# Attention sums: weighted one-hots from VectorE in place of weighted rows from ScalarE

**Profiler page.** How to read it: one execution, slowest core, us unless ns; L and a number is a source line. 1 busy time by engine, 2 the same in 40 slices (tenths; PEclk the granted TensorE clock), 3 DMA queues, 4 the chain that set the end, 5 groups by cost and what they waited for, 6 DMA issues and landing times. The chain is left out here.

```text
span 18425.6 us, 333194 instructions
## 1 busy us (share of the span) xinstructions
PE 11107.7 (60%) x72558; PEld 8517.1 (46%) x72559; DVE 10298.3 (56%) x36116; ACT 4431.5 (24%) x11901; POOL 9072.4 (49%) x10038
## 2 busy tenths in 40 slices
PE   6555555555553666666597466664466776667886
PEld 5333333333332555555486344442234665336776
DVE  9555555555552233333485577675246555887776
ACT  0111111111110222222211244002520112556665
POOL 0565665656653455555676344554620344553332
PEclk9766766766765666666555565775555555557988
DMA  9522222222213222222431599775664677785554
GB/s 376 222 65 62 65 64 64 65 62 65 65 62 72 51 59 58 58 58 58 73 68 42 117 312 309 233 223 163 207 198 120 217 240 232 264 265 186 180 178 144
DMA packets 2144345, 2589.93 MB, mean 141 GB/s; under 512 B 892241, under 2 KB 1761818, under 8 KB 2144194
## 3 DMA queue, kind: packets, MB, share of 16 engines
q1 hardware_dynamic: 1749158, 1741.66, 32.7%
q0 software_dynamic: 353792, 655.17, 11.2%
q10 hardware_dynamic: 41244, 191.56, 2.7%
HBM read 1738.44 MB, written 848.86 MB: 140 GB/s over the span
## 5 line engine op out<-in xcount | busy, mean ns | idle before, releaser
L566 POOL DMA_INDIRECT edges_by_dst<-rec,pos x1568 | 1542.2, 984 | 2014.4 <-DVE rec L501 1510.7
L989 POOL DMA_INDIRECT sc_rows<-src_table,sc_idx x1664 | 1586.0, 953 | 1421.2 <-DVE sc_tp L1087 742.0
L566 POOL DMA_INDIRECT edges_by_cell<-rec,pos x1568 | 1550.5, 989 | 525.3 <-issue 522.9
L1757 PE MATMUL ex_rows<-table,ex_oh 128*128 x6528 | 1134.3, 347 | 978.4 <-DVE ex_stage L1733 295.2
L1039 PE MATMUL sc_loc<-dst_table,sc_ohT 128*128 x3328 | 772.8, 405 | 1070.0 <-ACT sc_ohT L1005 1021.7
L1757 PEld LDWEIGHTS ex_rows<-table,ex_oh 128*128 128x128 bf16 x6528 | 770.2, 133 | 1342.2 <-issue 1297.6
L1845 PE MATMUL gs_part<-gs_rows,gs_oh 128*128 128x192 bf16 x6528 | 1011.9, 317 | 515.2 <-issue 208.5
L2253 PE MATMUL at_part<-cell_edge_term,key_in_block 128*66 128x128 f32 x8704 | 1174.0, 296 | 245.2 <-issue 198.3
L1098 DVE TENSOR_TENSOR sc_qk<-sc_loc,sc_kv 128x256 f32<-128x256 f32 x416 | 176.6, 425 | 1918.4 <-ACT sc_kv L1018 1345.2
L530 DVE SCALAR_TENSOR_TENSOR junk<-rowb,keycol,earlier 128x128 f32<-128x128 f32 (+1 forms) x3136 | 1149.3, 414 | 153.4 <-issue 149.5
L2253 PEld LDWEIGHTS at_part<-cell_edge_term,key_in_block 128*66 128x66 f32 x8704 | 1080.5, 152 | 318.5 <-issue 309.0
(11 more groups left out here) (402 smaller groups left out, 26689.7 us busy)
## 6 DMA issues: line engine op xcount, KB each, us to landing
ex_keys<-src_key_rows SPq DMA_DIRECT2D x1632, 128.0 KB
gs_rows<-dst_rows_by_src SPq DMA_DIRECT2D x1088, 192.0 KB
rowb<-sort_key_rows SPq DMA_DIRECT2D x392, 512.0 KB
ex_keys<-dst_key_rows SPq DMA_DIRECT2D x1088, 128.0 KB
dst_rows_by_src<-patY ACTq DMA_DIRECT2D x1, 104448.0 KB
rows_by_src<-ex_stage SPq DMA_DIRECT2D x544, 192.0 KB
scored_dst_rows_by_src<-patZ ACTq DMA_DIRECT2D x1, 71808.0 KB
scored_rows_by_src<-ex_stage SPq DMA_DIRECT2D x544, 132.0 KB
```

Of the source, the lines that this page charges most:

```text
L566: nc.gpsimd.indirect_dma_start(out=out, out_offset=bass.IndirectOffsetOnAxis(ap=pos[:, u, k, j:j + 1], axis=0), in_=row, in_offset=None).t ...
L989: nc.gpsimd.indirect_dma_start(out=rows[:, u, j, :], out_offset=None, in_=tabS, in_offset=bass.IndirectOffsetOnAxis(ap=idx[:, u, j:j + 1], ...
L1757: m = nc.tensor.matmul(rows[k][u % deep][r // 2][:, r % 2, 0:W], oh[k][:, u % deep, r * P:(r + 1) * P], t3[:, bass.ds(held[k][u], 1), :].r ...
```

**Starting point.**

| what | us |
|---|---|
| time before, median of 3 (18435.0 to 18460.02) | 18447.63 |
| the profiled execution's own time | 18427.33 |
| its span | 18425.6 |
| TensorE matmuls busy, whole span | 11107.7 |
| VectorE busy, whole span | 10298.3 |
| ScalarE busy, whole span | 4431.5 |
| GpSimd busy, whole span | 9072.4 |

**Computes.**

```python
    def _L3_gnn_ref(x, edge_index, edge_attr, batch_id, W, a):
        ...
        xt = x @ W
        ...
        logits = jax.nn.leaky_relu(s_node[src] + d_node[dst] + e_all, NEG_SLOPE) / T
        m = jax.ops.segment_max(logits, dst, num_segments=num_nodes)
        z = jnp.exp(logits - m[dst])
        denom = jax.ops.segment_sum(z, dst, num_segments=num_nodes)
        att = z / denom[dst]
        h_src = xt[src]
        out = jax.ops.segment_sum(att[:, None] * h_src, dst, num_segments=num_nodes)
        return out
```

**Patch.** The one-hots are written slot by slot, by four instructions of 128 x 128 with two operands per partition, the key and the weight: (iota == key) * weight. TensorE takes the rows as they landed as weights of its array. ScalarE scales no rows; it copies the keys of each quad into a small buffer `near`. The loads of rows wait for products instead of messages, and TensorE itself waits for the rows to land.

```diff
-        msg = K.kl[0][:, 0:RING * SLOTS * W].rearrange("p (w r c) -> p w r c", w=RING, r=SLOTS)
+        near = sb("near", [P, 2, 2, QUAD, SLOTS])
...
                 def load_rows(i, u):
                     q = i * RING + u
-                    wait(sp, s_msg, (q - 1) * E)
+                    wait(sp, s_mm, (q - 1) * E)
...
                 for q in range(D.NG // QUAD):
-                    wait(pool, s_msg, (q - 1) * E)
+                    wait(pool, s_mm, (q - 1) * E)
...
             def _(act):
+                def near_keys(i, u):
+                    q = i * RING + u
+                    wait(act, s_oh, (q - 1) * E)
+                    for k, of in enumerate((K.keyA, K.keyB)):
+                        m = nc.scalar.copy(near[:, u % 2, k, :, :], of[:, bass.ds(q * QUAD, QUAD), :])
+                    m.then_inc(s_near.sem, 1)
+
                 def weights(i, u):
                     q = i * RING + u
                     wait(act, s_a, q + 1)
-                    wait(act, s_msg, (q - 1) * E)
+                    wait(act, s_oh, (q - 1) * E)
                     nc.scalar.activation(z[:, u % 2, :, :, :], arg[:, u % 2, :, :, :], ACT.Exp).then_inc(s_z.sem, 1)
-
-                def messages(i, u):
-                    q = i * RING + u
-                    wait(act, s_z, q + 1)
-                    for k in range(2):
-                        wait(act, s_in[k][u % 2], (i * (RING // 2) + u // 2 + 1) * 16 * (QUAD if k == 0 else 1))
-                    for e in range(E):
-                        k, v = e // QUAD, e % QUAD
-                        wait(act, s_mm, q * E + e - RING + 1)
-                        for r in range(SLOTS):
-                            m = nc.scalar.activation(msg[:, e % RING, r, :], rows[k][:, u % 2, v, r, :], ACT.Copy, scale=z[:, u % 2, k, v, r:r + 1])
-                        m.then_inc(s_msg.sem, 1)
-                skewed(act, n, [(0, messages), (1, weights)])
+                skewed(act, n, [(1, near_keys), (1, weights)])
...
                     for e in range(E):
+                        k, v = e // QUAD, e % QUAD
+                        if v == 0:
+                            wait(pe, s_in[k][u % 2], (i * (RING // 2) + u // 2 + 1) * 16 * (QUAD if k == 0 else 1))
                         wait(pe, s_oh, q * E + e + 1)
-                        wait(pe, s_msg, q * E + e + 1)
                         wait(pe, s_acc, q * E + e - RING + 1)
                         for r in range(SLOTS):
-                            m = nc.tensor.matmul(part[e % RING][:, 0, :], msg[:, e % RING, r, :], oh[:, e % RING, r, :],
+                            m = nc.tensor.matmul(part[e % RING][:, 0, :], rows[k][:, u % 2, v, r, :], oh[:, e % RING, r, :],
                                                  start=r == 0, stop=r == SLOTS - 1)
...
-                def onehots(q, e):
+                def onehots(q, u, e):
                     k, v = e // QUAD, e % QUAD
+                    if e == 0:
+                        wait(dve, s_near, q + 1)
+                        wait(dve, s_z, q + 1)
                     wait(dve, s_mm, q * E + e - RING + 1)
-                    of = (K.keyA, K.keyB)[k][:, bass.ds(q * QUAD + v, 1), :].rearrange("p o r -> p (o r)")
-                    nc.vector.tensor_tensor(oh[:, e % RING, :, :], bcast(K.iota[:, :], 1, [P, SLOTS, P]), bcast(of, 2, [P, SLOTS, P]),
-                                            ALU.is_equal).then_inc(s_oh.sem, 1)
+                    for r in range(SLOTS):
+                        m = nc.vector.tensor_scalar(oh[:, e % RING, r, :], K.iota[:, :], near[:, u % 2, k, v, r:r + 1], z[:, u % 2, k, v, r:r + 1],
+                                                    ALU.is_equal, ALU.mult)
+                    m.then_inc(s_oh.sem, 1)
```

More of the change, by code:

```diff
@@ L2177, in attention_sums @@
         s_ohT = [counts.get(f"expand_onehots{k}") for k in range(2)]
-        s_l, s_m, s_a, s_z, s_oh, s_msg, s_mm = (counts.get(f"att_{x}") for x in (
-            "looked_up", "maxima", "arguments", "weights", "onehots", "messages", "products"))
+        s_l, s_m, s_a, s_z, s_oh, s_near, s_mm = (counts.get(f"att_{x}") for x in (
+            "looked_up", "maxima", "arguments", "weights", "onehots", "near", "products"))
         view = YB[0:D.NCH, :].rearrange("(g p) c -> p g c", p=P)
@@ L2286, in arguments @@
                     nc.vector.tensor_tensor(arg[:, u % 2, :, :, :], score[:, :, bass.ds(q * QUAD, QUAD), :], most[:, u % 2, :, :, :], ALU.subtract).then_inc(s_a.sem, 1)
-                def onehots(q, e):
+                def onehots(q, u, e):
                     k, v = e // QUAD, e % QUAD
+                    if e == 0:
+                        wait(dve, s_near, q + 1)
+                        wait(dve, s_z, q + 1)
                     wait(dve, s_mm, q * E + e - RING + 1)
-                    of = (K.keyA, K.keyB)[k][:, bass.ds(q * QUAD + v, 1), :].rearrange("p o r -> p (o r)")
-                    nc.vector.tensor_tensor(oh[:, e % RING, :, :], bcast(K.iota[:, :], 1, [P, SLOTS, P]), bcast(of, 2, [P, SLOTS, P]),
-                                            ALU.is_equal).then_inc(s_oh.sem, 1)
+                    for r in range(SLOTS):
+                        m = nc.vector.tensor_scalar(oh[:, e % RING, r, :], K.iota[:, :], near[:, u % 2, k, v, r:r + 1], z[:, u % 2, k, v, r:r + 1],
+                                                    ALU.is_equal, ALU.mult)
+                    m.then_inc(s_oh.sem, 1)
                 def first_onehots(i, u):
                     for e in range(AHEAD):
-                        onehots(i * RING + u, e)
+                        onehots(i * RING + u, u, e)
                 def sums(first, end):
@@ L2303, in run @@
                             if e + AHEAD < E:
-                                onehots(q, e + AHEAD)
+                                onehots(q, u, e + AHEAD)
                             k, v = e // QUAD, e % QUAD
@@ L2320, in attention_sums @@
             finished(*[(s, 8 * NQs) for s in s_key[k]], *[(s, (QUAD if k == 0 else 1) * 8 * NQs) for s in s_in[k]], (s_ohT[k], NQs))
-        finished((s_acc, 2 * D.NG), *[(s, NQs) for s in (s_l, s_m, s_a, s_z)], *[(s, 2 * D.NG) for s in (s_oh, s_msg, s_mm)])
+        finished((s_acc, 2 * D.NG), *[(s, NQs) for s in (s_l, s_m, s_a, s_z, s_near)], *[(s, 2 * D.NG) for s in (s_oh, s_mm)])
 def turn_sums(nc, counts, D, K, name, accT, xt, den):
```

**Effect.** Change in run time: +2.2%.

The changed kernel takes 18866.03 us (median of 8, 18845.0 to 18897.18), against 18449.75 us for the kernel before (18428.75 to 18482.07) on the same chips: a ratio of 1.0224, 95% interval 1.0213 to 1.0235. It is 416 us slower, and nearly all of that lies in the attention sums: TensorE's products there ran from 16719.6 to 18312.9 us before and run from 16733.2 to 18744.7 us now, 2011.5 us instead of 1593.3.

The account below looks back on a forecast made before the run. The prediction took TensorE to set the pace in the attention sums. Onto the kernel before, 18449.75 us, it put 0.5 us of exposed VectorE work a quad, 136 quads, 70 us: 18520 us, range 18410 to 18690 us.

Parts of the forecast that it names:

- The price of the one-hots: Attention sums, VectorE: four instructions of 345 ns, 0.90 to 1.14 us a group instead of 0.63, adding 2.2 to 4.1 us a quad.
- The step that failed: how much of that is hidden: Attention sums: 2.2 of 2.7 us added VectorE work a quad hides behind TensorE; 0.5 us exposed, 70 us in all.
- The slack that the forecast counted on: Start of each quad: VectorE waits 1.73 us for TensorE after its first four one-hots, so part of the added work hides.
- The step on the later loads: Attention sums: row loads released by products start a little later but should still land within a quad; no cost given.
- The step on ScalarE: Attention sums: the 1094.7 us of ScalarE scaling removed lies off the path and returns almost nothing; its messages held TensorE 5.9 us.
- the forecast's best case: Small one-hots cost as with constants, VectorE hidden, TensorE regains 37 us of waits: 18405 us; chance 0.15 of over 0.2% faster.

**Why the prediction missed.**

The forecast was 18520 us with a range to 18690; the kernel took 18866 us. The direction was right and so was the price of the new one-hots, the 0/1 matrices that tell TensorE which node an edge belongs to. What failed is the share of that price that was to be hidden, and two losses were put at nothing. All of it lies in the attention sums, the stage of 136 quads of eight groups each.

The main cause of the measured outcome is that VectorE came to set the pace with its one-hots. With only the one-hots put back to one instruction of 512 elements, which leaves the weight out, and all else of the change kept, the kernel took 18321.27 us; writing them in four, with two operands per partition each, cost 545 us, with the losses that came in their train.

**The price of the one-hots held.** The forecast gave 345 ns for an instruction with two operands, and 0.90 to 1.14 us for a group's four. Measured: 349 ns, and 1.03 us from the start of a group's one-hots to the add behind them. In the kernel before a group took 0.60 to 0.63 us, so VectorE got some 3.2 us more work a quad of eight groups. With the second operand made a constant the instruction fell to 286 ns, the group to 0.78 us and the kernel to 18683.96 us. One such step more would put four instructions with constants alone at some 0.53 us a group, an estimate, no more than the one large instruction took: the price lies in the operands rather than in the cutting in four. The Trainium skill ("VectorE: DVE Perf Modes", the section on the TRN2 errata) says that VectorE pays a fixed cost for each instruction that reads SBUF, so that many small ones lose what one large one pays once. The trace agrees for an instruction by itself, 227 ns for 128 elements with constants against 684 ns for 512; in a row the small ones overlap, and by the estimate above nothing of that loss is left here.

**The step that failed: how much of that is hidden.** The forecast let 2.2 of 2.7 us a quad vanish behind TensorE and left 0.5 us, 70 us in all; the middle of its own range for the added work, 2.2 to 4.1 us, is nearer 3.2. The stage grew by 3.1 us a quad (2011.5 - 1593.3 us over 136 quads). Of these, 1.3 us went when the gathers were released half a quad earlier (a stage of 1839.5 us), 0.8 us when VectorE's loop body was halved as well (1732.4 us), and 1.0 us stayed, twice the 0.5 us that the forecast left exposed. Against the kernel with one-hots of one instruction (a stage of 1479.9 us) 1.9 us stayed of the 3.2 us added. In 400 us of the stage TensorE's matmuls were busy 328.65 us before and 294.21 us now: VectorE is the engine the rest waits for. The slack that the forecast counted on, a wait of 1.73 us behind the first four one-hots, did not shrink: in the slower kernel a wait of 1.92 us stands in the same place.

**The step on the later loads.** The forecast said only that the rows should still land in time, and they did: no wait of TensorE is put down to them. It missed what else the later loads bring. The gathers now start with the quad, and while GpSimd issues four of them, for some 5 us, TensorE's signals of its first products came up to 3.5 us late, so that VectorE stood 1.9 us before its first add in about seven quads of ten. This was not new: in the kernel before, where the gathers started 2.2 us earlier against the quad, 67 adds had waited 107 us for late signals, against 98 adds and 173 us now, so that part of the waits that looked like slack was none. With the gathers released half a quad earlier, and nothing else changed, 2 such adds were left, quads fell from 14.09 to 12.17 us and the kernel to 18674.64 us, 1.0139 of the time before instead of 1.0224. Putting ScalarE's scaling back, which also brings the gathers forward, had the same effect: 18633.56 us, quicker than the change in spite of 4352 more instructions of ScalarE.

**A loss the forecast did not have: the length of the code.** Four instructions for one lengthen VectorE's loop body from 244 to 308, and at that length its instructions are fetched again at every turn: 133 packets of code in a stretch that had 13, and 5.8 us of idle VectorE at a turn instead of 1.7. With VectorE's loop turned every two quads instead (158 instructions) the packets fell to 9 and the kernel to 18767.88 us, 98 us less. The Trainium skill ("Runtime: NRT & Kernel Launch", "Instruction fetch mechanics") describes code held in a small window that is filled in blocks, and a taken branch to a target outside it as a stall for a fetch. The trace agrees in the fetches, and in the stall at the turn; it can't show the size of the window.

**The step on ScalarE.** The forecast gave the scaling that goes away almost no value, since its messages held TensorE for 5.9 us only. With one-hots of one instruction, no scaling and the later loads the kernel took 18321.27 us against 18451.56, 0.67% less. Where VectorE paced, the missing scaling gave nothing: with it put back the kernel took 1.0102 of the time before, without it and with early gathers 1.0139. A wait charged to an engine does not say what the exchange with it costs; which part of the 0.67% came from the scaling was not taken apart. A slip besides: the 37 us of waits that the forecast's best case gives back end at 18410 us, not at the 18405 us it names.

Taken together: 1.0224 falls to 1.0139 with the gathers early and to 1.0096 with the short loop body as well, and the rest is VectorE's work, 12.2 us a quad where the kernel before took 10.8 to 11.5 away from the turns. Why the signals come late while gathers are issued at that point is open. With the gathers half a quad earlier, signals that fell among the issues were on time, so the issuing alone does not explain it; the loads of keys and of the other rows start at the quad's start in both.

**What to carry to other kernels.**

Count the operands that an instruction reads per partition, not only its elements: each cost some 60 ns an instruction here, and an instruction cut in four pays it four times. Before calling added work hidden, sum that engine's whole chain over one period, and do not count its present wait as slack until it is known what ends it. A change of what releases a load moves the load's start, and a longer loop body can move code; look at both in the trace. Here they cost 172 and 107 us of the stage, and what stayed of the added work 139 us.

**What was not expected of the hardware.**

Signals of four groups of finished products were held for up to 3.5 us and then came 0.09 us apart, with the gathers of GpSimd and the loads of SyncE started together at a quad's start; the kernel before had shorter cases of it, and with the gathers earlier 2 adds waited for one where 98 had. And 64 more instructions in a loop body of 244 were enough to have the body's code fetched at every turn, five packets of 8.2 KB, for 4 us more of idle engine each time.
